# Row softmax spread by DMA, hc formed on VectorE, attention output read from PSUM

**Trace summary.** One profiled execution on the slowest core, in us unless ns is written; L12 is line 12 of the kernel. 1 busy time (PEld: TensorE's weight loads), 2 busy tenths in 40 slices (PEclk: granted clock), 3 DMA queues, 4 the chain that ended last, 5 costly groups with the idle time before them and its releaser, 6 DMA issues.

```text
span 452.5 us, 7657 instructions
## 1 busy us (share of the span) xinstructions
PE 403.9 (89%) x2248; PEld 329.4 (73%) x2248; DVE 296.4 (65%) x965; ACT 214.9 (47%) x628; POOL 235.9 (52%) x311
## 2 busy tenths in 40 slices
PE   3797699989989799899989999989988989989987
PEld 1576578768778688687777878877877868778865
DVE  1556686667857675757866676686865675855474
ACT  2444545525545545354554545544554536454421
POOL 1313335545746456474753576574734566546574
PEclk9998899969999989999999999999999999999999
DMA  6953222313322322233222332332222323100001
GB/s 164 306 173 100 79 76 78 93 66 102 100 69 88 101 66 82 88 101 97 71 89 77 93 90 80 98 101 74 93 79 65 103 79 90 56 24 24 22 14 35
DMA packets 30361, 39.48 MB, mean 87 GB/s; under 512 B 4080, under 2 KB 26320, under 8 KB 30320
## 3 DMA queue, kind: packets, MB, share of 16 engines
q1 hardware_dynamic: 30320, 38.98, 28.9%
HBM read 31.63 MB, written 3.67 MB: 78 GB/s over the span
## 4 chain that ended last, share of the span: by engine, by line
PE 52%; DVE 28%; ACT 8%; issue 7%; DMA 1%; POOL 1%; SPq 1%; DVEq 0%; ACTq 0%; POOLq 0%
PE bank_m L355 22%; PE bank_q L355 7%; PE bank_q L422 6%; DVE wp L687 6%; PE bank_s L389 6%; DVE x L648 3%; PE bank_t L412 3%; DVE f L669 2%; ACT o_act L481 2%; ACT a_norm L493 2%; PE bank_r L434 2%; DVE gate_w L613 2%; ACT batt L500 2%; PE bank_r L455 2%; DVE nmax L627 1%
## 5 line engine op out<-in xcount | busy, mean ns | idle before, releaser
L481 ACT ACTIVATE o_act<-bank_m,w 128x256 f32<-128x256 f32 x162 | 67.4, 466 | 63.8 <-PE bank_m L355 63.6
L355 PE MATMUL bank_m<-wexp_hi,hT_hi 128*128 128x512 f32 x224 | 93.9, 419 | 2.1 <-DVE xt L564 2.1
L355 PE MATMUL bank_m<-wexp_hi,hT_lo 128*128 128x512 f32 x224 | 88.7, 396 | 0.0
L355 PE MATMUL bank_m<-wexp_lo,hT_hi 128*128 128x512 f32 x224 | 88.3, 394 | 0.0
L389 PE MATMUL bank_s<-cT,qT 128*112 128x375 f32 x128 | 52.3, 534 | 16.1 <-DVE top_idx L694 12.8
L739 POOL TENSOR_TENSOR o_pair<-o_act 128x512 f32<-128x512 f32 x27 | 34.7, 1285 | 40.2 <-ACT o_act L481 40.2
L430 PEld LDWEIGHTS bank_h<-aT,c_in 125*128 125x128 f32 x384 | 50.3, 200 | 2.9 <-ACT aT L496 0.8
L730 POOL TENSOR_TENSOR hq_lo<-hq,hq_hi 128x224 fp32r<-128x224 f32 x32 | 23.6, 738 | 55.3 <-ACT hq_hi L511 55.3
L430 PE MATMUL bank_h<-aT,c_in 125*128 125x112 f32 x384 | 50.2, 283 | 0.3 <-ACT aT L496 0.3
L355 PEld LDWEIGHTS bank_m<-wexp_lo,hT_hi 128*128 128x128 f32 x224 | 42.2, 189 | 10.2
L489 ACT ACTIVATE a_exp<-bank_s,nmax 112x375 f32<-112x375 f32 x32 | 18.4, 575 | 65.5 <-DVE nmax L627 65.5
(11 more groups left out here) (92 smaller groups left out, 884.9 us busy)
## 6 DMA issues: line engine op xcount, KB each, us to landing
cT<-in_ctx_t SPq DMA_DIRECT2D x32, 375.0 KB, 3.1
c_in<-in_ctx SPq DMA_DIRECT2D x32, 375.0 KB
x_in<-in_x SPq DMA_DIRECT2D x32, 112.0 KB, 2.3
out_x<-xt SPq DMA_DIRECT2D x28, 128.0 KB, 3.0
wexp<-in_L_ffn_We SPq DMA_DIRECT2D x2, 1024.0 KB, 13.8
wqv<-in_L_xattn_W_qv SPq DMA_DIRECT2D x1, 1024.0 KB, 7.7
xt<-x SPq DMA_DIRECT2D x8, 112.0 KB, 2.2
xt<-x SPq DMA_DIRECT2D x8, 96.0 KB, 2.1
```

The costliest lines, as they stand in the source:

```text
L355: mm = pe.matmul(dst, lhs[a], rhs[b], start=first and n == 0, stop=last and n == 2)
L481: ins = act.activation(o_act[t % 2][:, 2 * (u - 1) + j, :], bank_m[n % 2][:, j * D:(j + 1) * D], ACT.Copy, scale=w8[:, t, 2 * u + j:2 * u ...
```

**Old kernel.**

| what | value |
|---|---|
| median of 3 runs | 453.1 us (452.92 to 454.03) |
| the profiled execution, its own time | 454.66 us |
| its span | 452.5 us |
| PE busy | 403.9 us, 89% |
| PE weight loads busy | 329.4 us, 73% |
| DVE busy | 296.4 us, 65% |
| ACT busy | 214.9 us, 47% |
| POOL busy | 235.9 us, 52% |
| mean granted TensorE clock | 0.981 |
| chain that ended last, by engine | PE 52%, DVE 28%, ACT 8%, issue 7% |
| expert weights: DMA issues, size each, issue to landing | 2, 1024 KB, 13.8 us |
| small copies xt<-x: size each, issue to landing | 96 or 112 KB, 2.1 or 2.2 us |

**Task.**

```python
def xattn(hc, hq, w_sim, b_sim, W_qv, b_qv):     # hc = layernorm(x), hq = context
    Sim = (hc @ w1)[:, :, None] + (hq @ w2)[:, None, :] + einsum('bid,bjd->bij', hc * w3, hq) + b_sim[0]
    A = softmax(Sim, axis=2)
    hq_hat = einsum('bij,bjd->bid', A, hq)
    Batt = softmax(max(Sim, axis=2), axis=1)              # one row of 112 per batch
    hc_bar = einsum('bi,bid->bd', Batt, hc)[:, None, :]
    feats = concat([hc, hq_hat, hc * hq_hat, hc * broadcast(hc_bar)])
    return feats @ W_qv + b_qv

def ffn(x, Wg, We):
    gate = softmax(x @ Wg)
    top_val, top_idx = top_k(gate, 2)
    top_w = top_val / (sum(top_val) + 1e-9)
    return sum(take(x @ We[e], top_idx) * top_w)

x = x + tanh(g_xattn[0]) * xattn(layernorm(x), ctx_1024, ...)
x = x + tanh(g_ffn[0]) * ffn(layernorm(x), Wg, We)
```

**Change tried.** The normalized row `batt_n` is formed on VectorE in one partition and copied by a DMA to 128 partitions (`bb`); hc is then two multiply-and-sum instructions of VectorE over eT. The column product and the product over e on TensorE go, and the copies of their results. `hq` in SBUF goes: f and hq_lo read bank_h, hq_lo moves from GpSimd to VectorE, f_hi from VectorE to ScalarE. On VectorE `wp` moves behind top_idx, and gate_weights into the next step ahead of x2. The expert weights are loaded in four parts in steps 0 to 2.

```diff
@@ SyncE
-            for k in range(KD):
-                sp.dma_start(wexp[:, k, :, :], w_exp[:, k * P:(k + 1) * P, :].rearrange("e q n -> q e n")).then_inc(s_wexp, 16)
+            def load_wexp(u):
+                for k in range(KD):
+                    sp.dma_start(wexp[:, k, 2 * u:2 * u + 2, :],
+                                 w_exp[2 * u:2 * u + 2, k * P:(k + 1) * P, :].rearrange("e q n -> q e n")).then_inc(s_wexp[u], 16)
...
                 if has(s - 1):
                     repack(s - 1)
+                if has(s):
+                    sp.wait_ge(s_batt_n, s + 1)
+                    wait(sp, s_hc, s - 1)
+                    sp.dma_start(bb[s % 2][:, :], batt_n[s % 2][0:1, :].unsqueeze(1).to_broadcast([1, P, L])).then_inc(s_bb[s % 2], 16)
+                for u in {0: (0,), 1: (1,), 2: (2, 3)}.get(s, ()):
+                    load_wexp(u)
                 slot(s, 0)
@@ TensorE
-                    wait(pe, s_hc, s)
+                    wait(pe, s_batt, s)
                     pe.transpose(bank_r[0:1, 0:L], m[:, s:s + 1], ident[0:L, 0:L]).then_inc(s_mT_tr, 1)
...
-                    pe.wait_ge(s_batt_rinv, s + 1)
-                    pe.matmul(bank_r[0:L, M_COL:M_COL + 1], batt[0:1, :], batt_rinv[0:1, s:s + 1],
-                              start=True, stop=True).then_inc(s_col_mm, 1)
...
                 slot(s, 1)
-                if has(s):
-                    pe.wait_ge(s_col, s + 1)
-                    for k in range(KD):
-                        mm = pe.matmul(bank_r[:, HC_COL + k:HC_COL + k + 1], e[s % 3][:, k * P:(k + 1) * P],
-                                       batt_col[:, s:s + 1], start=True, stop=True)
-                    mm.then_inc(s_hc_mm, 1)
@@ ScalarE
                     act.wait_ge(s_av, s + 1)
-                    act.copy(hq[:, :, :], bank_h[:, 0:KD * L].rearrange("q (k l) -> q k l", k=KD)).then_inc(s_hq, 1)
-                    act.wait_ge(s_col_mm, s + 1)
-                    act.copy(batt_col[:, s:s + 1], bank_r[0:L, M_COL:M_COL + 1]).then_inc(s_col, 1)
                     wait(act, s_qv, s)
                     act.copy(hq_hi[:, :, :], bank_h[:, 0:KD * L].rearrange("q (k l) -> q k l", k=KD)).then_inc(s_hq_hi, 1)
...
                     ins.then_inc(s_qT, 1)
+                if has(s):
+                    act.wait_ge(s_f, s + 1)
+                    wait(act, s_qv, s)
+                    act.copy(f_hi[:, :, :], f[:, :, :]).then_inc(s_f_hi, 1)
                 slot(s, 1)
@@ VectorE
+                if s - 1 in group_end_steps:
+                    gate_weights(group_end_steps[s - 1])
                 if s % 2 == 0 and has(s + 2):
                     stats_pair(s + 2)
...
                     dve.reciprocal(batt_rinv[0:1, s:s + 1], batt_sum[0:1, s:s + 1]).then_inc(s_batt_rinv, 1)
+                    dve.wait_ge(s_batt_rinv, s + 1)
+                    dve.tensor_scalar(batt_n[s % 2][0:1, :], batt[0:1, :], batt_rinv[0:1, s:s + 1], None,
+                                      ALU.mult).then_inc(s_batt_n, 1)
...
-                    dve.tensor_tensor(f[:, :, :], eT[s % 2][:, :, :], hq[:, :, :], ALU.mult).then_inc(s_f, 1)
-                if has(s):
-                    dve.wait_ge(s_f, s + 1)
+                    hq = bank_h[:, 0:KD * L].rearrange("q (k l) -> q k l", k=KD)
+                    dve.tensor_tensor(f[:, :, :], eT[s % 2][:, :, :], hq, ALU.mult).then_inc(s_f, 1)
                     wait(dve, s_qv, s)
-                    dve.tensor_copy(f_hi[:, :, :], f[:, :, :]).then_inc(s_f_hi, 1)
+                    dve.tensor_tensor(hq_lo[:, :, :], hq, hq_hi[:, :, :].bitcast(F32), ALU.subtract).then_inc(s_hq_lo, 1)
...
                 slot(s, 1)
                 if has(s):
-                    dve.wait_ge(s_hc_mm, s + 1)
-                    dve.tensor_copy(hc[:, s, :], bank_r[:, HC_COL:HC_COL + KD]).then_inc(s_hc, 1)
-                    dve.wait_ge(s_hc, s + 1)
-                    if s == 0:
-                        dve.wait_ge(s_wqv, 16)
-                    wait(dve, s_qv, s)
-                    for k in range(KD):
-                        ins = dve.scalar_tensor_tensor(out=wp[:, k, :], in0=wqv[:, 3 * KD + k, :], scalar=hc[:, s, k:k + 1],
-                                                       in1=wqv[:, k, :], op0=ALU.mult, op1=ALU.add)
-                    ins.then_inc(s_wp, 1)
+                    dve.wait_ge(s_bb[s % 2], 16 * (s // 2 + 1))
+                    for k in range(KD):
+                        ins = dve.tensor_tensor_reduce(hc_junk[:, k, :], eT[s % 2][:, k, :], bb[s % 2][:, :], 1.0, 0.0,
+                                                       ALU.mult, ALU.add, hc[:, s, k:k + 1])
+                    ins.then_inc(s_hc, 1)
...
                     dve.max_index(top_idx[:, t, :], top[:, t, :], bank_s[:, 0:E]).then_inc(s_idx, 1)
+                if has(s):
+                    dve.wait_ge(s_hc, s + 1)
+                    if s == 0:
+                        dve.wait_ge(s_wqv, 16)
+                    wait(dve, s_qv, s)
+                    for k in range(KD):
+                        ins = dve.scalar_tensor_tensor(out=wp[:, k, :], in0=wqv[:, 3 * KD + k, :], scalar=hc[:, s, k:k + 1],
+                                                       in1=wqv[:, k, :], op0=ALU.mult, op1=ALU.add)
+                    ins.then_inc(s_wp, 1)
...
-                if s in group_end_steps:
-                    gate_weights(group_end_steps[s])
@@ GpSimd
-                if has(s):
-                    pool.wait_ge(s_hq_hi, s + 1)
-                    pool.wait_ge(s_hq, s + 1)
-                    low(hq_lo[:, :, :], hq[:, :, :], hq_hi[:, :, :], s_hq_lo)
```

More of the change, by code:

```diff
@@ L139, in gated_cross_attention_moe @@
         batt_rinv = sb("batt_rinv", [1, B])
-        batt_col = sb("batt_col", [L, B])
+        batt_n = [sb(f"batt_n{p}", [1, L]) for p in range(2)]
+        bb = [sb(f"bb{p}", [P, L]) for p in range(2)]
+        hc_junk = sb("hc_junk", [P, KD, L])
         hc = sb("hc", [P, B, KD])
-        hq = sb("hq", [P, KD, L])
         hq_hi = sb("hq_hi", [P, KD, L], F32R)
@@ L185, in gated_cross_attention_moe @@
         bank_m = [bank("bank_m0"), bank("bank_m1")]
-        M_COL, HC_COL = 128, 136
         s_small = sem("s_small")
@@ L190, in gated_cross_attention_moe @@
         s_wqv = sem("s_wqv")
-        s_wexp = sem("s_wexp")
+        s_wexp = [sem(f"s_wexp{u}") for u in range(UNITS)]
         s_x = [sem(f"s_xin{p}") for p in range(4)]
@@ L227, in gated_cross_attention_moe @@
         s_batt_rinv = sem("s_batt_rinv")
-        s_col_mm = sem("s_col_mm")
-        s_col = sem("s_col")
-        s_hc_mm = sem("s_hc_mm")
+        s_batt_n = sem("s_batt_n")
+        s_bb = [sem(f"s_bb{p}") for p in range(2)]
         s_hc = sem("s_hc")
         s_av = sem("s_av")
-        s_hq = sem("s_hq")
         s_hq_hi = sem("s_hq_hi")
@@ L426, in _ @@
                     pe.wait_ge(s_c[s % 2], 16 * (s // 2 + 1))
-                    wait(pe, s_hq_hi, s)
+                    wait(pe, s_hq_lo, s)
                     for k in range(KD):
@@ L498, in _ @@
                     act.wait_ge(s_m_nmax, s + 1)
-                    wait(act, s_col_mm, s)
+                    wait(act, s_batt_n, s)
                     act.activation(batt[0:1, :], bank_r[0:1, 0:L], ACT.Exp, bias=m_nmax[0:1, s:s + 1],
@@ L504, in _ @@
                     act.wait_ge(s_av, s + 1)
-                    wait(act, s_f, s)
-                    wait(act, s_hq_lo, s)
-                    act.copy(hq[:, :, :], bank_h[:, 0:KD * L].rearrange("q (k l) -> q k l", k=KD)).then_inc(s_hq, 1)
-                    act.wait_ge(s_col_mm, s + 1)
-                    act.copy(batt_col[:, s:s + 1], bank_r[0:L, M_COL:M_COL + 1]).then_inc(s_col, 1)
                     wait(act, s_qv, s)
@@ L538, in _ @@
                     act.wait_ge(s_shift1, b // 2 + 1)
-                    wait(act, s_hc_mm, b - 2)
+                    wait(act, s_eT_tr, b - 2)
                     wait(act, s_s1, b - 2)
@@ L548, in _ @@
                 for u in wexp_splits.get(s, ()):
-                    act.wait_ge(s_wexp, 16 * KD)
+                    act.wait_ge(s_wexp[u], 16 * KD)
                     act.copy(wexp_hi[:, :, u * UW:(u + 1) * UW], unit_weights(u)).then_inc(s_wexp_hi, 1)
@@ L666, in _ @@
                 if has(s):
-                    dve.wait_ge(s_hq, s + 1)
+                    dve.wait_ge(s_hq_hi, s + 1)
                     wait(dve, s_f_lo, s)
-                    dve.tensor_tensor(f[:, :, :], eT[s % 2][:, :, :], hq[:, :, :], ALU.mult).then_inc(s_f, 1)
-                if has(s):
-                    dve.wait_ge(s_f, s + 1)
+                    hq = bank_h[:, 0:KD * L].rearrange("q (k l) -> q k l", k=KD)
+                    dve.tensor_tensor(f[:, :, :], eT[s % 2][:, :, :], hq, ALU.mult).then_inc(s_f, 1)
                     wait(dve, s_qv, s)
-                    dve.tensor_copy(f_hi[:, :, :], f[:, :, :]).then_inc(s_f_hi, 1)
+                    dve.tensor_tensor(hq_lo[:, :, :], hq, hq_hi[:, :, :].bitcast(F32), ALU.subtract).then_inc(s_hq_lo, 1)
```

(10 more changed lines are left out.)

**Forecast.** The prediction took TensorE to bound the middle of the kernel, with VectorE as second limit. Its terms, -29 - 5 + 12 = -22 us, gave 431 us, range 422 to 444 us 8 times in 10.

**After the run.** The edit cost 5.6% of the run time.

The changed kernel takes 478.7 us (median of 4 runs, 475.9 to 480.8) against 453.0 us before (median of 4, 452.9 to 454.0). The ratio is 1.056, 95% interval 1.049 to 1.063: clearly slower. The profiled execution took 475.93 us, its span is 474.1 us, mean granted clock 0.963.

The account below looks back on a forecast made before the run.

Parts of the forecast that it names:

- TensorE bounds the middle, the change takes up to 29 us off it: TensorE, 200 to 300 us: busy 95.81 of 100 us; dropping two products for hc saves up to 29 us over 32 steps.
- the 0.91 us of weight loads: TensorE, each step: gapless weight loads of the column product (0.27 us) and four-pass hc product (0.64 us) go.
- wp behind top_idx gives 5 us, wp and the gate ahead of nmax take back 12: VectorE queue: similarity product waits less for top_idx, 5 us gained; wp and gate selection ahead of nmax cost 12 us.
- VectorE's load stays about level: VectorE: f_hi leaves (0.54 us), f falls from 0.81 to 0.45; hq_lo (0.45) and two hc sums (0.33 each) are added.
- the way to the other side: VectorE before hc: broadcast lands late, top_idx and nmax follow late, 1.2 us more per step, 462 us; any slowdown over 0.3%: chance 0.06.

**Why the prediction was wrong.**

Forecast were 431 us (422 to 444) and faster with chance 0.91; measured were 478.7 us, ratio to before 1.056.

**The main cause.** The kernel is slower because VectorE, in order, waits in every step until the row softmax has been copied from one partition to all 128, and wp, top_idx and nmax, which the next step's TensorE work needs, stand behind that wait. The copy takes 3.9 us from issue to landing; VectorE idles 70.5 us in all for it. With the copy still issued but not waited for (hc summed with other weights) the kernel took 415.7 us: the wait costs 63.0 us. All the rest of the change is a gain of 37.6 us against the 453.3 us of the kernel before, measured beside it. Some of the 63.0 us comes by way of the clock: the granted clock was 0.939 to 0.963 with the wait and 0.982 to 0.995 without. In the changed kernel TensorE was busy for 0.59 of the 4 us from 272 us on, and over the next 4 us the granted clock was 0.65, so some of that time was at 1.2 in place of 2.4 GHz. The same 2056 matmuls were busy for 385.6 us with the wait and 372.9 us without, so by this estimate the clock is worth 13 us at most, and it comes with the idling that the wait makes.

**"TensorE bounds the middle, the change takes up to 29 us off it": the mechanism held, the size is 22 us.** With hc formed on TensorE again and all else of the change kept, the kernel took 436.8 us; with neither those products nor the copy, 414.9 us. The difference, 21.9 us, is 0.68 us per step against the 0.91 us of weight loads. It is a net figure, since batt_n and two longer sums on VectorE stand in for the products and their copies. The 0.91 us rested on loads that follow one another without a gap; its own row for the column product shows an idle 0.25 us just before them, a wait for batt_rinv, so "without a gap" did not hold there.

**"wp behind top_idx gives 5 us, wp and the gate ahead of nmax take back 12": wrong in the net.** With hc on TensorE, the new order, the PSUM reads and the loads in parts together gave 16.5 us (453.3 to 436.8), where these terms came to a loss of 7. The wait for top_idx fell from 12.8 to 1.9 us, and VectorE was busy for 269.0 us in place of 296.4. The runs do not separate the shares of the order, the PSUM reads and the loads in parts.

**"VectorE's load stays about level": held.** f went from 0.81 to 0.38 us and hq_lo costs 0.38 (0.45 forecast for each); the sums for hc cost 0.39 us each in the mean against 0.33, and reading out each sum another 0.08. VectorE's busy time was 296.4 us before, 283.3 us in the changed kernel, and 300.0 us with neither the copy nor the wait. Of the 16.7 us between the last two, 9.9 are wp and the sums, as many instructions in both and shorter in the changed kernel.

**The step that failed** is VectorE's wait for the broadcast, which the sum put at nothing. The late broadcast stood only as the way to the other side, with its landing set beside the 2.2 us of the repack's copies. Measured is 3.9 us, and VectorE gets there 2.2 us early. The danger was named by its right mechanism, but priced at 1.2 us more per step, which gave 462 us, where the wait cost 2.0 us per step (63.0 us over 32 steps), and any slower outcome was given 6 chances in 100. The 2.2 us was read from copies whose rows come from as many partitions as they go to; this one reads one partition 128 times. With a tile of 128 partitions as the source, and copy and wait otherwise the same, the copy landed in 1.8 us, VectorE waited 8.7 us in all and the kernel took 428.1 us. That this is close to the forecast of 431 is chance: a gain of 16.5 us where a loss of 7 was forecast stands against 21.9 instead of 29 us saved on TensorE and against 12.4 us more than with the copy not waited for (428.1 - 415.7, on two chips).

**What carried the wait.** With top and top_idx moved ahead of the wait the kernel took 459.7 us: 19 of the 63 us went through top_idx to the similarity product. The other 44 stay with what still stands behind the wait, wp and nmax: in that kernel VectorE still waits 56.1 us for the copy, and TensorE's transposes wait 48.6 us for a_norm, which needs nmax, against 21.4 in the changed kernel. This second way is read from the profile; no run took it away alone. Issuing the copy ahead of the repack gave 474.8 us with a landing of 4.0 us: standing behind the repack was not the cause. The other transfers that landed later (x_in 3.7 us instead of 2.3) cost nothing that can be told apart: without the copy at all the kernel took 414.9 us, with the copy issued and not waited for 415.7.

**What to carry to other kernels.**

A transfer put into the middle of an engine's in-order queue is priced by its time from issue to landing minus what the engine has to do meanwhile, and everything behind the wait pays, not only the reader; take that time from a copy with the same source pattern, not the same size. Moving work off the busiest engine is a gain only if the new way is not a longer chain: here 0.68 us per step of TensorE was bought with about 2 us per step on the chain. The best kernel of these runs that computes all of the reference is the one that leaves hc on TensorE and keeps the rest of the change, 436.8 us.

**What the runs showed of the hardware.**

- A copy of 128 rows of 448 bytes landed after 1.8 us when read from 128 partitions and after 3.9 us when read from one, with an estimated 3.0 and 13.9 us of DMA engine time. The Trainium skill, "DMA: Bandwidth & Descriptors", section "Specifications", gives 512 bytes as the smallest transfer for line rate. Both copies have rows shorter than that, so that rule does not explain the difference. At 1.8 us for 56 KB the short rows landed no later than the repack's rows of 1 KB (2.2 us for 112 KB).
- A VectorE product of two SBUF tensors took longer while GpSimd was at work; with one input in PSUM it did not. Timeline of the kernel before (start, us, engine line, what), without and with GpSimd at work:

```profile
18.73 0.39 DVE L669 TENSOR_TENSOR f<-eT,hq 128x224 f32<-128x224 f32 x1 [2.30 <-ACT hq L507]
...
206.24 0.74 POOL L749 TENSOR_TENSOR o_pair<-o_act 128x256 f32<-128x256 f32 x1 [3.44 <-ACT o_act L481]
...
206.42 0.80 DVE L669 TENSOR_TENSOR f<-eT,hq 128x224 f32<-128x224 f32 x1 [0.46 <-ACT hq L507]
```

  Over 32 steps f took 0.39 to 1.36 us before. In 23 of them a GpSimd instruction (o_pair or hq_lo) had started ahead of it, and each of these f ended 0.24 to 0.26 us after that instruction's end; the other nine took 0.39 us. In the changed kernel, from PSUM, 14 of the 32 ran while o_pair did, and none was held up:

```profile
204.12 0.73 POOL L752 TENSOR_TENSOR o_pair<-o_act 128x256 f32<-128x256 f32 x1 [0.34 <-ACT o_act L479]
...
204.30 0.39 DVE L672 TENSOR_TENSOR f<-eT,bank_h 128x224 f32<-128x224 f32 x1
```

```profile
L672 DVE TENSOR_TENSOR f<-eT,bank_h x32: 371/386/389, 18.8 to 433.9; 128x224 f32<-128x224 f32 x32
```

  The Trainium skill, "SBUF — State Buffer", section "SBUF: two separate sides", has a VectorE operation with two SBUF inputs and a GpSimd operation that reads SBUF contend for one shared pair of ports, which whichever starts first holds for its whole instruction. By that rule f has to wait for the rest of the GpSimd instruction, and the trace agrees: o_pair ended at 206.98 us and f at 207.22.
